# A three-stage transformer block on one core: first and last chunk in half chunks

## What was changed

Chunk 0 in norms 0 and 1 and chunk 3 in norm 2 are now two sets of two tiles each (A_SETS, B_SETS): norm, transposes, FFN, output projection, residual and store are done by set; the q and k products of chunk 0 too, while its rounded copies, its v product and the attention loop stay whole. Chunk 1's norm 0 is scaled on VectorE (VECTOR_SETS). Set u is chunk u - 1 from chunk 1 on in A_SETS. The helpers (turn_normed, ffn_up, ffn_down, relu, normed_hi, normed_lo, norm_stats, norm_apply, the residuals) take a set and its column range in place of a chunk. TensorE multiplies the identity by itself 11 times ahead of its first transpose, half of proj is loaded from ScalarE's queue, and W2 and w_out change places in the order of the loads. Chunk 2's first transposes and its first two up projections move forward: to before the loop and to steps 0 and 1. On GpSimd, clearing proj_padded and adding b2 to chunk 0 come earlier. Behind the last step of the loop, the order of the up and down projections of chunk 2 and the last output projection is another.

```diff
+END = TILES[-1]
+A_SETS = ((0, 0, TILES[0] // 2), (0, TILES[0] // 2, TILES[0])) + tuple((c, 0, TILES[c]) for c in range(1, NC))
+B_SETS = tuple((c, 0, TILES[c]) for c in range(NC - 1)) + ((NC - 1, 0, END // 2), (NC - 1, END // 2, END))
+SETS = (A_SETS, A_SETS, B_SETS)
+VECTOR_SETS = (range(0, 3), range(0, 2), range(NC - 1, NC + 1))
...
-        VECTOR_NORM = {(0, 0), (1, 0), (2, NC - 1)}
+        def set_tiles(k, u):
+
+            c, a, b = SETS[k][u]
+            return c, range(a, b), slice(a * P, b * P)
+
+        def normed_before(k, u, on_vector):
+
+            return sum(b - a for v, (_, a, b) in enumerate(SETS[k][:u]) if (v in VECTOR_SETS[k]) == on_vector)
+
+        def set_of(c):
+            return c + 1
+
+        def load_proj(eng, half):
+            for term in (HI_HI, LO_HI, HI_LO):
+                first = half * KROWS + term
+                eng.dma_start(proj_rows[first:(half + 1) * KROWS:TERMS, :, :],
+                              proj.rearrange("h d f -> d h f")).then_inc(w_loaded[W_PROJ], 16)
...
+            for u in range(2):
+                _, tiles, _ = set_tiles(0, u)
+                sp.dma_start(x_in[:, tiles.start:tiles.stop, :], x_tiles[:, tiles.start:tiles.stop, :]).then_inc(x_first[u], 16)
             sp.dma_start(w1[:, :], W1).then_inc(w_loaded[W_W1], 16)
             sp.dma_start(wqkv_rows[:, :, :], w_qkv.rearrange("(s r) d -> r s d", s=3)).then_inc(w_loaded[W_QKV], 16)
-            sp.dma_start(w2[:, :, :], W2.rearrange("(i p) d -> p i d", p=P)).then_inc(w_loaded[W_W2], 16)
+            sp.dma_start(wout_rows[:, :], w_out).then_inc(w_loaded[W_OUT], 16)
             load_x(1)
             sp.dma_start(b2_bc[:, :], b2.rearrange("(a d) -> a d", a=1).broadcast_to([P, D])).then_inc(w_loaded[W_B2], 16)
-            sp.dma_start(wout_rows[:, :], w_out).then_inc(w_loaded[W_OUT], 16)
+            sp.dma_start(w2[:, :, :], W2.rearrange("(i p) d -> p i d", p=P)).then_inc(w_loaded[W_W2], 16)
             sp.wait_ge(rows_set, 1)
-            load_proj(0)
-            load_proj(1)
+            load_proj(sp, 1)
+            load_x(2)
+            sp.dma_start(bout_bc[:, :], b_out.rearrange("(a d) -> a d", a=1).broadcast_to([P, D])).then_inc(w_loaded[W_BOUT], 16)
             sp.wait_ge(pool_set, 3)
             move_ones(0)
...
@@ TensorE, inside the steps of the main loop @@
-                    if new:
+                    if new and old:
                         if older:
                             wait(pe, hidden_ready[1], NI * (c - 1))
                         else:
-                            wait(pe, x1_ready, c + 2)
-                        turn_normed(0, c + 2, GB)
+                            wait(pe, x1_ready, um + 1)
+                        turn_normed(0, un, GB)
+                    if new and not old:
+                        ffn_up(0, un, 0, GC)
                 elif s == 1:
                     if older:
                         ffn_down(1, c - 2, 3, GA)
+                    if new and not old:
+                        ffn_up(0, un, 1, GA)
...
-                elif s == 7:
+                    if old and not mid:
+                        ffn_up(1, c - 1, 0, GC)
+                elif s == 7 and mid:
                     if old:
...
             pe.wait_ge(ident_set, 1)
+            keep_busy(11)
             pe.wait_ge(w_loaded[W_B1], 16)
             pe.transpose(SO[:, 0:NI], b1_rows[:, :], ident[0:NI, 0:NI]).then_inc(b1_turned, 1)
             turn_normed(0, 0, GA)
+            turn_normed(0, 1, GB)
             pe.wait_ge(w_loaded[W_QKV], 16)
             for s in range(3):
                 pe.transpose(W1A[:, s * D:(s + 1) * D], wqkv_rows[:, s, :], ident[:, :])
             pe.wait_ge(w_loaded[W_OUT], 16)
             pe.transpose(W1A[:, 3 * D:4 * D], wout_rows[:, :], ident[:, :]).then_inc(w_turned, 1)
             pe.wait_ge(w1_lo_ready, 1)
-            for i, bank in enumerate((W0A, W0B, GB, GC)):
+            pe.wait_ge(b1_ready, 1)
+            for i, bank in enumerate((W0A, W0B, GC, SO)):
                 ffn_up(0, 0, i, bank)
+            for i, bank in enumerate((W1B, GA, GB)):
+                ffn_up(0, 1, i, bank)
+            pe.wait_ge(hidden_ready[0], 1)
+            ffn_up(0, 1, 3, W0A)
             pe.wait_ge(w_loaded[W_W2], 16)
+            pe.wait_ge(hidden_ready[0], 2)
             for i in range(NI):
-                ffn_down(0, 0, i, W1B)
-            pe.wait_ge(b1_ready, 1)
-            turn_normed(0, 1, SO)
-            ffn_up(0, 1, 0, W0A)
-            ffn_up(0, 1, 1, W0B)
-            ffn_up(0, 1, 2, GC)
-            ffn_up(0, 1, 3, GA)
-            turn_normed(1, 0, GB)
+                ffn_down(0, 0, i, W0B)
+            turn_normed(0, 2, GC)
+            for i in range(NI):
+                ffn_down(0, 1, i, SO)
+            for i, bank in enumerate((W1B, GA, GB)):
+                ffn_up(0, 2, i, bank)
+            pe.wait_ge(x1_ready, 1)
+            turn_normed(1, 0, W0B)
+            ffn_up(0, 2, 3, W0A)
+            pe.wait_ge(x1_ready, 2)
+            turn_normed(1, 1, SO)
+            pe.wait_ge(hidden_ready[0], NI * 2 + 3)
+            ffn_down(0, 2, 0, GB)
             pe.wait_ge(wqk_ready, 2)
             pe.wait_ge(wv_ready, 1)
-            qk_product(0, 0, W1A)
-            pe.wait_ge(x1_ready, 1)
-            qk_product(0, 1, W1B)
+            for u in range(2):
+                qk_product(u, 0, W1A)
+                qk_product(u, 1, W1B)
             v_product(0, SO)
-            for i in range(NI):
-                ffn_down(0, 1, i, GB)
+            for i in range(1, NI):
+                ffn_down(0, 2, i, GB)
             pe.wait_ge(proj_ready, 2)
             pe.wait_ge(ones_moved, 16)
             feature_product(0)
             pe.wait_ge(qk_lo_ready, 2)
             feature_product(1)
+            turn_normed(0, 3, GA)
...
             mix(HEADS * NC - 1)
+            ffn_up(1, NC - 2, 1, GA)
+            pe.wait_ge(feat_ready, HEADS * NC)
+            ffn_up(1, NC - 2, 2, W0A)
+            pe.wait_ge(hidden_ready[1], NI * (NC - 2) + 1)
+            turn_attn(NC - 1, GC)
+            ffn_up(1, NC - 2, 3, W0B)
+            out_product(NC - 1, SO)
+            out_product(NC, GC)
             pe.wait_ge(hidden_ready[1], NI * (NC - 2) + 2)
             for i in range(NI):
                 ffn_down(1, NC - 2, i, GA)
-            turn_attn(NC - 1, GC)
-            out_product(NC - 1, SO)
             turn_normed(2, NC - 1, GB)
-            for i, bank in enumerate((W0A, W0B, W1A, W1B)):
+            pe.wait_ge(x2_ready, NC)
+            turn_normed(2, NC, SO)
+            for i, bank in enumerate((W1A, W1B, W0A, W0B)):
                 ffn_up(1, NC - 1, i, bank)
+            pe.wait_ge(x2_ready, NC + 1)
+            ffn_up(1, NC, 0, GC)
+            ffn_up(1, NC, 1, GB)
+            pe.wait_ge(hidden_ready[1], NI * (NC - 1) + 1)
+            ffn_up(1, NC, 2, W1A)
+            pe.wait_ge(hidden_ready[1], NI * (NC - 1) + 2)
+            ffn_up(1, NC, 3, W1B)
+            pe.wait_ge(xn_lo[2], NC + 1)
             for i in range(NI):
-                ffn_down(1, NC - 1, i, GC)
+                ffn_down(1, NC - 1, i, SO)
+            pe.wait_ge(x3_ready, NC - 1)
+            for i in range(NI):
+                ffn_down(1, NC, i, GA)
...
@@ ScalarE @@
+            act.wait_ge(rows_set, 1)
+            load_proj(act, 0)
             act.wait_ge(w_loaded[W_W1], 16)
             nc.scalar.copy(w1_hi[:, :], w1[:, :]).then_inc(w1_hi_ready, 1)
...
@@ VectorE @@
-            norm_stats(0, 0, x_in[:, rows(0), :])
-            norm_apply(0, 0, x_in[:, rows(0), :])
+            halves = [slice(a, b) for _, a, b in A_SETS[0:2]]
+            for u in range(2):
+                dve.wait_ge(x_first[u], 16)
+                norm_stats(0, u, x_in[:, halves[u], :])
+            for u in range(2):
+                norm_apply(0, u, x_in[:, halves[u], :])
             dve.wait_ge(w1_hi_ready, 1)
             nc.vector.tensor_tensor(w1_lo[:, :], w1[:, :], w1_hi[:, :].bitcast(F32), ALU.subtract).then_inc(w1_lo_ready, 1)
             normed_lo(0, 0, GA)
+            normed_lo(0, 1, GB)
             dve.wait_ge(x_loaded[1], 16)
-            norm_stats(0, 1, x_in[:, rows(1), :])
+            norm_stats(0, 2, x_in[:, rows(1), :])
             dve.wait_ge(w_turned, 1)
             turned_w = W1A.rearrange("p (s c) -> p s c", c=D)
             for s in range(2):
                 nc.vector.tensor_copy(wqk[:, :, s * HALF * HD:(s + 1) * HALF * HD].rearrange("p g (d h) -> p g d h", h=HALF),
                                       turned_w[:, s, :].rearrange("p (g h d) -> p g d h", g=2, h=HALF)).then_inc(wqk_ready, 1)
-            ffn_a_residual(0, W1B)
-            normed_lo(0, 1, SO)
-            norm_apply(1, 0, x1)
-            dve.wait_ge(x_loaded[2], 16)
-            norm_stats(0, 2, x_in[:, rows(2), :])
+            norm_apply(0, 2, x_in[:, rows(1), :])
+            ffn_a_residual(0, W0B)
+            normed_lo(0, 2, GC)
+            ffn_a_residual(1, SO)
```

(130 more changed lines are left out.)

222 lines of the change are left out of this document (125 added, 97 removed).

## The program it belongs to

```
def _layernorm(x, eps=1e-05):
    m = jnp.mean(x, axis=-1, keepdims=True)
    v = jnp.var(x, axis=-1, keepdims=True)
    return (x - m) / jnp.sqrt(v + eps)

def ffn(h):                       # W1 (128, 512), W2 (512, 128)
    return relu(h @ W1 + b1) @ W2 + b2

def attn(x):                      # 8 heads of 16, proj (8, 16, 128), blocks of 32 tokens
    q, k, v = split(x @ w_qkv.T)  # each to (b, h, block, 32, 16)
    qp = elu(q @ proj) + 1.0
    kp = elu(k @ proj) + 1.0
    kv = einsum('bhcsf,bhcsd->bhcfd', kp, v)
    num = einsum('bhcsf,bhcfd->bhcsd', qp, kv)
    z = 1.0 / (einsum('bhcsf,bhcf->bhcs', qp, kp.sum(axis=3)) + 1e-08)
    return (num * z[..., None]) @ w_out.T + b_out

x = x + 0.5 * ffn(_layernorm(x))
x = x + attn(_layernorm(x))
x = x + 0.5 * ffn(_layernorm(x))
```

## The kernel as it stood

| | before |
|---|---|
| median of 2 runs | 165.65 us (164.61 to 166.69) |
| the profiled execution: its own time | 164.42 us |
| the profiled execution: its span | 162.6 us |
| mean granted TensorE clock | 0.927 |
| busy: TensorE matmul | 126.9 us (78%) |
| busy: VectorE | 91.0 us (56%) |
| busy: ScalarE | 82.7 us (51%) |
| busy: GpSimd | 75.9 us (47%) |

### Its profile

One profiled execution on the slowest core, in us unless ns is written; L12 is line 12 of the kernel. 1 busy time (PEld: TensorE's weight loads), 2 busy tenths in 40 slices (PEclk: granted clock), 3 DMA queues, 4 the chain that ended last, 5 costly groups with the idle time before them and its releaser, 6 DMA issues.

```text
span 162.6 us, 4342 instructions
## 1 busy us (share of the span) xinstructions
PE 126.9 (78%) x1845; PEld 100.5 (62%) x1845; DVE 91.0 (56%) x225; ACT 82.7 (51%) x130; POOL 75.9 (47%) x74
## 2 busy tenths in 40 slices
PE   0389577945899993999998999786999389933891
PEld 0268554934668972777885886564886267921690
DVE  4660486376758559869519656966456940254101
ACT  3225316351798464578747657856656535111240
POOL 3339428998801787907951920795000760005000
PEclk9999959996899999599999999999999956996599
DMA  5868000593008200004600002460002000020002
GB/s 166 238 93 209 5 2 4 218 226 72 4 0 295 98 4 0 4 0 160 233 4 0 6 0 69 158 233 0 4 4 64 0 8 0 0 64 0 0 0 64
DMA packets 10618, 11.02 MB, mean 68 GB/s; under 512 B 740, under 2 KB 6888, under 8 KB 10600
## 3 DMA queue, kind: packets, MB, share of 16 engines
q1 hardware_dynamic: 10592, 10.75, 22.1%
q10 hardware_dynamic: 8, 0.00, 0.0%
HBM read 2.36 MB, written 1.05 MB: 21 GB/s over the span
## 4 chain that ended last, share of the span: by engine, by line
issue 31%; PE 28%; POOL 23%; DVE 8%; ACT 4%; DMA 3%; SPq 1%; POOLq 0%; DVEq 0%
POOL xn L821 10%; PE G L286 6%; POOL v_blocks L845 5%; PE wide L309 4%; POOL rstd L814 3%; POOL x_b L825 3%; DMA b_bc<-in_L_ffn_b_dram 3%; PE G L294 2%; ACT expo L553 2%; PE SO L320 2%; PE wide L278 2%; DVE x L705 2%; PE SO L335 2%; DVE stats L645 2%; DVE gap L649 2%
## 5 line engine op out<-in xcount | busy, mean ns | idle before, releaser
L682 DVE SCALAR_TENSOR_TENSOR feat<-expo,wide 128x1024 f32<-128x1024 f32 x32 | 38.8, 1218 | 23.9 <-ACT expo L553 23.8
L553 ACT ACTIVATE expo<-wide,minus_one 128x1024 f32<-128x1024 f32 x32 | 35.6, 1116 | 17.9 <-PE wide L309 17.9
L814 POOL TENSOR_TENSOR rstd<-var_eps,minus_half 128x4 f32<-128x4 f32 x12 | 13.4, 1115 | 62.2 <-DVE var_eps L656 62.2
L286 PE MATMUL G<-w,hidden 128*128 128x128 f32 x224 | 27.9, 277 | 0.0
L309 PE MATMUL wide<-qk_packed,proj_padded 128*128 128x512 f32 x64 | 23.9, 458 | 5.0 <-DVE feat L682 5.0
L286 PEld LDWEIGHTS G<-w,hidden 128*128 128x128 f32 x224 | 26.9, 191 | 1.1
L536 ACT ACTIVATE hidden<-G,b_cols 128x512 f32<-128x512 f32 x24 | 16.5, 689 | 7.1 <-PE G L280 6.7
L320 PE MATMUL SO<-feat 128*32 128x32 f32 x1024 | 16.2, 205 | 4.1 <-DVE feat L682 3.9
L845 POOL TENSOR_TENSOR v_blocks<-v_rows,own_block 128x2176 f32<-128x2176 f32 x4 | 15.6, 3892 | 8.1 <-ACT v_rows L547 8.1
L821 POOL TENSOR_SCALAR xn<-x,mean,rstd 128x128 f32<-128x128 f32 x24 | 18.8, 799 | 0.6
L320 PEld LDWEIGHTS SO<-feat 128*32 128x32 f32 x1024 | 14.4, 119 | 4.8 <-issue 4.3
(11 more groups left out here) (88 smaller groups left out, 183.3 us busy)
## 6 DMA issues: line engine op xcount, KB each, us to landing
qk_packed<-qk_hi SPq DMA_DIRECT2D x16, 256.0 KB, 2.6
qk_packed<-qk_lo SPq DMA_DIRECT2D x8, 256.0 KB, 3.1
x_in<-in_L_attn_x_dram SPq DMA_DIRECT2D x4, 256.0 KB, 5.7
qk_packed<-sixteenth SPq DMA_DIRECT2D x2, 512.0 KB, 6.6
out_dram<-x SPq DMA_DIRECT2D x4, 256.0 KB, 2.3
w<-in_L_ffn_W_dram SPq DMA_DIRECT2D x2, 256.0 KB, 3.7
proj_rows<-in_L_attn_proj_dram SPq DMA_DIRECT2D x6, 64.0 KB, 2.4
wqkv_rows<-in_L_attn_w_qkv_dram SPq DMA_DIRECT2D x1, 192.0 KB, 3.2
```

Of the source, the lines that this page charges most:

```text
L286: mm = pe.matmul(bank[:, t * D:(t + 1) * D], hidden[f][:, i, t * P:(t + 1) * P], w2[:, i, :], start=(i == 0 and t == 0), stop=(i == NI - 1 ...
L553: nc.scalar.activation(expo[:, n % 2, :, tokens(c)], wide[n % 2][:, :, tokens(c)], ACT.Exp, bias=minus_one[:, 0:1]).then_inc(exp_done, 1)
L682: nc.vector.scalar_tensor_tensor(out=feat[:, n % FEAT_BUFS, :, tokens(c)], in0=expo[:, n % 2, :, tokens(c)], scalar=1.0, in1=wide[n % 2][: ...
L814: nc.gpsimd.tensor_tensor(rstd[k][:, 0:n], var_eps[k][:, 0:n], minus_half[:, 0:n], ALU.pow).then_inc(rstd_ready[k], 1)
```

## Forecast, written ahead of the run

The prediction took serial chains at the two ends to be what the change acts on, the start's running through GpSimd: 165.65 - 5 (start) - 6 (end) = 154.7 us, stated as 155.3 us for possible GpSimd waits, range 151.5 to 160.

## Timing with the edit

The kernel now needs 9.1% less time.

| | before | after |
|---|---|---|
| median | 165.64 us (163.92 to 167.75, 10 runs) | 150.03 us (148.99 to 151.15, 11 runs) |
| ratio after / before | | 0.9093, 95% interval 0.9048 to 0.9138 |
| the profiled execution: its own time | 164.42 us | 151.59 us |
| the profiled execution: its span | 162.6 us | 149.8 us |
| busy: TensorE matmul | 126.9 us (78%) | 130.0 us (87%) |

So the profiles are used for where the time went, not for its last 3 us.

What follows compares the result with a forecast made beforehand.

Steps and rivals of the forecast that it cites:

- The direction, faster by far more than 2%: Whole kernel: faster by over 2%, chance 0.92; within 2%, 0.06; slower, 0.02.
- The time of 155.3 us: Whole kernel: the forecast time, set above the sum of 154.7 us in case some earlier start is lost waiting on GpSimd.
- the lower bound of 151.5 us: Whole kernel: the fast end of the forecast range, 151.5 to 160 us.
- I count 5 us for the start: Start: about 5.9 us of GpSimd work leaves the first residual's wait, VectorE's norm and split residual take 1 us back.
- 6 us for the end: End: some 4 us from bringing the last turn forward plus 2 us from halves after it and a higher clock.
- Some 4 us forward: End: chunk 2's down projection fills the norm's wait and up projections move earlier, bringing the last turn some 4 us forward.
- The part behind the turn: End, after the last turn: halves overlap copy, subtraction and matmuls, final add and store halve; with the clock, 2 us.
- The granted clock should rise: End, stretch with the up projections: the clock of 0.59 should rise as TensorE waits less; within the 2 us.
- The middle ... the change hardly touches: Middle of the kernel: a dense pipeline on TensorE, ScalarE and VectorE, hardly touched by the change; no gain counted.
- The strongest way to the other side: GpSimd's queue and late weights absorb the start's gain, halves double small instructions, only 2.5 us of tail remain: 163 us.
- the sum of the prediction: Whole kernel: 165.65 us less 5 us for the start and 6 us for the end, 154.7 us.

## Review

### Why the prediction came out wrong

The main cause: at the start of the kernel two chains, GpSimd's queue and TensorE's projections of chunk 0, ended within 0.2 us of each other ahead of chunk 0's residual (the output of FFN A added to x). The change shortened both at once, which also kept TensorE's clock up. Chunk 0's first residual starts at 13.5 us in place of 18.3 us, and the first head's features at 29.3 us in place of 37.1 us. Neither chain is worth that alone. With GpSimd's part of the change alone the old kernel took 165.79 us against 165.81 us. With GpSimd's old order put back into the changed kernel it took 158.93 us against 150.03 us, and its first features started at 36.5 us, so that all the other changes at the start, with the idle time that they then met, won 0.6 us.

**The direction, faster by far more than 2%:** right. The time of 155.3 us and the lower bound of 151.5 us were both too high; 150.03 us were measured, a gain of 15.6 us where 10.3 us were forecast.

**The step that failed, "I count 5 us for the start":** the stage measured 7.8 us, and the reason given for the 5 us was wrong. The count took GpSimd's queue (a norm of 3.14 us, a clearing of 1.75 us, a root of 1.1 us; they add up to 6.0 us, not 5.9) as the one thing that chunk 0's residual waited for. The trace does name GpSimd as what released it, but TensorE ended chunk 0's down projection within 0.2 us of it. Timeline of the kernel before:

```profile
13.41 0.63 PE L278 MATMUL G<-xnT_hi,w_hi 128*128 128x512 f32 x1
...
14.48 3.73 PE L286 MATMUL wide<-w,hidden 128*128 128x128 f32 x32
...
16.96 1.28 POOL L825 TENSOR_TENSOR x_b<-x_in,b_half 128x512 f32<-128x512 f32 x1
...
18.34 0.69 DVE L705 SCALAR_TENSOR_TENSOR x<-wide,x_b 128x512 f32<-128x512 f32 x1 [7.06 <-POOL x_b L825]
```

Its four up projections ran with 0.43 us a product until 13.8 us, then came 3.73 us of down products from 14.48 us on. With GpSimd out of the way the residual still started at 18.14 us. By the prediction's reason alone nothing would have been won at the start; that 5 us came as near to 7.8 us as it did is luck.

**What the 7.8 us are made of,** as an estimate from the rows of the two traces: TensorE's up products of chunk 0 take 2.9 us in place of 5.0 us, as they run at the full rate (half-width products 0.12 us apart); the first half's down projection takes 1.95 us in place of 3.73 us; and the whole begins 1.0 us earlier. Then chunk 1's first seven up products, 0.43 us apart before and 0.23 us after, give 1.4 us, and 0.75 us less of its down projection stand ahead of the first features. The last 1.1 us are no part of the plan: a small VectorE subtraction of chunk 1 no longer falls beside a long product of GpSimd (0.17 in place of 1.25 us). Together that is about 8 us against 7.8 us measured. Only GpSimd's part and the products of the identity were tried by themselves.

**What the count left out: waits cost clock.** With GpSimd's old order put back into the changed kernel, the residual came only 3.6 us later, but TensorE then stood idle for 3.3 us, the granted clock fell to 0.50 from 20 to 25 us, and the delay grew to 7.2 us at the first features. With the same queue and TensorE kept on products of the identity through the added wait, the clock stayed at 1.00, the first features started at 33.1 us and the kernel took 154.59 us, 4.3 us less. So about half of the 8.9 us is the wait, and the other half what follows from the idle TensorE: 2.2 us of slower products up to chunk 1's residual, 1.2 us of a VectorE instruction that then ran into a long one of GpSimd, and 0.9 us in the loop of heads. The 1.2 us are a matter of which instructions happen to meet, not of the clock itself. The Trainium skill, page "TensorE: Matmul & The Clock Gate", Part 1, says that half rate is the default state and that activity releases it. The two runs agree: the same products followed each other at 0.43 us with the idle time ahead of them, at 0.23 us without.

**The products of the identity at the very start:** the prediction gave them no term. Without them the kernel took 151.73 us against 150.03 us (151.41 to 151.94 us against 148.99 to 151.15 us); the trace shows 0.8 us of that, in which VectorE waits for TensorE ahead of the first residual. The size is loose, as the intervals of the two ratios overlap.

**"6 us for the end":** right in size, 5.7 us between the stages of the two profiles; with the end as before and the start as changed, the kernel took 155.2 and 156.0 us. The split was off. "Some 4 us forward" for the last turn (the transposition of chunk 3's normed rows) was 2.7 us (18.4 us after the last features before, 15.7 us after). Of the 3.84 us of down projection only 2.6 us had stood in the way, as the attention rows came 1.1 us after its start and were taken up at 142.1 us. And the up projections taken out of the way of the last mix run now between it and the transposition of the attention rows, at half clock, so in the changed kernel those rows are ready at 130.8 us and taken up at 132.4 us. The part behind the turn gave 3.0 us (14.1 against 11.1 us), not 2. With chunk 3 whole again in the new order the kernel took 153.50 us: the halves carry about 3 us of the end, the order the rest. "The granted clock should rise": only in part. The last 15.6 us run at 1.00, where the old kernel had 0.55 from 147.9 to 154.8 us, but the clock is 0.52 from 120.6 to 134.2 us, and over the whole end it is 0.80 against 0.79.

**"The middle ... the change hardly touches":** right. It took 93.0 us before and 93.7 us in the profile after. In the traces of the variants with the changed kernel's loop its length follows the clock: 91.9 us at 0.98, 92.8 to 93.2 us at 0.95, 93.8 us at 0.93.

**The strongest way to the other side** (the start's gain lost in GpSimd's queue and late weights, 163 us) did not come about: TensorE began chunk 0's down projection at 11.4 us without a wait for W2.

**What stays open:** the sum of the prediction, 154.7 us, is 4.7 us above the median. The start accounts for 2.8 us of that, while the end (5.7 in place of 6 us) and the loop (0.7 us more) go the other way by 1.0 us. The other 2.8 us are no stage of the two profiles: they show 12.8 us of the 15.6 us, as they stand 1.2 us below and 1.6 us above the medians of their kernels. The profile after is among the slowest in the loop (93.7 us at a clock of 0.93, where other traces of that loop have down to 91.9 us), which can explain those 1.6 us; the 1.2 us of the kernel before were not traced. Nor was the start tried in whole chunks with all else changed, so the shares above of the halves and of the clock are read from rows, not measured by a run.

### What to carry to other kernels

What a trace names as ending a wait is the last of possibly several things: before pricing its removal, look in the same stretch for what else ends within a few tenths of a microsecond of it, and price the change of all of them together. A wait that idles TensorE has a second price, the half clock of the products behind it: here 2.2 us in the products themselves, and 4.3 us with all that followed, beside 4.6 us for the wait. So price a removed wait with the products behind it at the rate of the full clock, and where the wait has to stay, try cheap products on a bank that nothing uses at that time.

### What the runs showed of the hardware

**A short VectorE instruction can take as long as what GpSimd is doing.** Timeline of the kernel before:

```profile
32.61 3.90 POOL L845 TENSOR_TENSOR v_blocks<-v_rows,own_block 128x2176 f32<-128x2176 f32 x1
...
35.28 1.25 DVE L649 TENSOR_TENSOR gap<-stats 128x4 f32<-128x4 f32 x1
```

The subtraction of four columns ends at 36.5 us, when GpSimd's product does. With GpSimd's old order in the changed kernel it starts at 33.4 us and takes 2.60 us, again up to the end of that product (32.10 + 3.88 = 35.98 us); out of its way it takes 0.17 us. A statistics instruction with one input, just ahead of it and beside the same product, was not lengthened (four in 0.87 us, as elsewhere). The Trainium skill, page "SBUF — State Buffer", section "SBUF: two separate sides", has it that a VectorE instruction with two SBUF inputs and a GpSimd instruction that reads SBUF need the same pair of ports, which the one that starts first holds for its whole length. The trace agrees for these rows, where GpSimd's product has two inputs. It does not for GpSimd's scaling of a tile, which also reads SBUF but has one tensor input, and there the measurement decides. Timeline of the changed kernel:

```profile
25.39 3.16 POOL L939 TENSOR_SCALAR xn<-x_in,mean,rstd 128x128 f32<-128x128 f32 x4
...
27.29 0.17 DVE L744 TENSOR_TENSOR gap<-stats 128x4 f32<-128x4 f32 x1
```

The same subtraction keeps its 0.17 us there, in the middle of four scalings.

**The granted clock in the table isn't the whole story at the start.** In the kernel before, products of 512 columns stood 0.43 us apart from 9.4 to 13.8 us, the distance that they have at a listed clock of 0.50 with GpSimd's old order in the changed kernel (20 to 25 us), while the clock is listed as 1.00 there; the distance of the products is the safer reading at the start.
